# Four reorderings in a two-layer graph attention kernel: the second layer's maximum and its spread, the eighth head's signs and mask product, and one transposed copy

**Profiler page.** One profiled execution on the slowest core, in us unless ns is written; L12 is line 12 of the kernel. 1 busy time (PEld: TensorE's weight loads), 2 busy tenths in 40 slices (PEclk: granted clock), 3 DMA queues, 4 the chain that ended last, 5 costly groups with the idle time before them and its releaser, 6 DMA issues.

```text
span 1232.7 us, 30486 instructions
## 1 busy us (share of the span) xinstructions
PE 1131.1 (92%) x12272; PEld 975.9 (79%) x12464; DVE 951.6 (77%) x2217; ACT 706.4 (57%) x1330; POOL 470.8 (38%) x559
## 2 busy tenths in 40 slices
PE   4668999999999999999999999999999999999876
PEld 2456879788887989888787978888797888878665
DVE  4477878796978879696887879698787969788472
ACT  3546657475575747566565756666574755756210
POOL 2333433443442444444343443434334434423200
PEclk9878999999999999999999999999999999999897
DMA  5010010111110011111001011100101110000000
GB/s 183 19 35 3 18 51 19 36 36 36 35 36 18 20 35 36 35 36 36 18 20 52 19 36 36 36 26 13 50 20 35 36 36 18 3 18 2 5 15 17
DMA packets 27962, 37.99 MB, mean 31 GB/s; under 512 B 1456, under 2 KB 18992, under 8 KB 27824
## 3 DMA queue, kind: packets, MB, share of 16 engines
q1 hardware_dynamic: 27824, 36.05, 9.1%
HBM read 27.66 MB, written 8.39 MB: 29 GB/s over the span
## 4 chain that ended last, share of the span: by engine, by line
PE 69%; DVE 14%; ACT 8%; issue 7%; POOL 1%; DMA 1%; POOLq 0%; ACTq 0%; DVEq 0%
PE b_banks L1109 13%; PE a_o L1093 13%; PE b_banks L1121 9%; PE a_o L1079 7%; PE b_banks L983 4%; PE b_banks L984 4%; PE b_banks L985 4%; DVE weights L771 4%; ACT SIGN L469 3%; PE b_banks L1130 2%; PE a_g L1054 2%; PE a_o L1002 2%; PE b_banks L1054 2%; DVE y_store L716 1%; PE b_banks L975 1%
## 5 line engine op out<-in xcount | busy, mean ns | idle before, releaser
L469 ACT ACTIVATE SIGN<-a_g,NEGR 128x512 int8<-128x512 f32 x512 | 310.0, 695 | 23.8 <-PE a_g L1054 23.8
L1109 PE MATMUL b_banks<-V,weights 128*128 128x129 f32 x2048 | 239.1, 275 | 0.8 <-DVE V L742 0.8
L1109 PEld LDWEIGHTS b_banks<-V,weights 128*128 128x128 f32 x2048 | 237.3, 192 | 3.0 <-issue 1.2
L1093 PE MATMUL a_o<-v_store,HIGH 128*128 128x66 bf16 x2048 | 206.8, 195 | 15.7 <-DVE HIGH L754 15.7
L1093 PE MATMUL a_o<-rest_store,HIGH 128*128 128x66 bf16 x2048 | 206.4, 195 | 0.0
L1093 PE MATMUL a_o<-LOW,HIGH 128*128 128x66 bf16 x2048 | 205.9, 194 | 0.0
L1093 PEld LDWEIGHTS a_o<-LOW,HIGH 128*128 128x128 fp8e4 x2048 | 192.9, 98 | 0.0
L1093 PEld LDWEIGHTS a_o<-rest_store,HIGH 128*128 128x128 fp8e4 x2048 | 192.6, 97 | 0.0
L1093 PEld LDWEIGHTS a_o<-v_store,HIGH 128*128 128x128 fp8e4 x2048 | 191.5, 97 | 0.0
L771 DVE SCALAR_TENSOR_TENSOR weights<-b_banks,SC_b,MASK 128x512 f32<-128x512 f32 x256 | 173.9, 739 | 0.6
L1121 PE MATMUL b_banks<-V,weights 128*128 128x257 f32 x512 | 124.4, 392 | 9.2 <-DVE weights L771 9.2
(11 more groups left out here) (168 smaller groups left out, 2460.7 us busy)
## 6 DMA issues: line engine op xcount, KB each, us to landing
ADJ<-in_adj_dram SPq DMA_DIRECT2D x16, 1024.0 KB, 5.4
X<-in_x_dram SPq DMA_DIRECT2D x16, 512.0 KB, 3.9
out_dram<-OUT SPq DMA_DIRECT2D x16, 512.0 KB, 3.0
V<-in_L_gnn_W_dram SPq DMA_DIRECT2D x2, 512.0 KB, 8.3
WP<-in_L_gnn_W_proj_dram SPq DMA_DIRECT2D x1, 256.0 KB
weights<-in_L_gnn_W_att_dram SPq DMA_DIRECT2D x1, 256.0 KB
weights<-in_L_gnn_att_dst_dram SPq DMA_DIRECT2D x1, 256.0 KB, 8.8
weights<-in_L_gnn_att_src_dram SPq DMA_DIRECT2D x1, 256.0 KB, 8.8
```

The costliest lines, as they stand in the source:

```text
L469: ins = act.activation(SIGN[h % 2][:, b, :], a_g.t[:], ACT.Sign, bias=NEGR[:, b, h:h + 1])
L1093: ins = pe.matmul(bk.t[:, at:at + 2 * C0], HIGH[h % 2][:, j, b * P:(b + 1) * P].bitcast(F8), PARTS[k][:, j, h], start=(j == 0 and k == 0), ...
L1109: ins = pe.matmul(bk.t[:, at:at + F1 + 1], W[(p + h) % 2][:, j, b * P:(b + 1) * P], V1[:, j, h, :], start=(j == 0), stop=(j == NB - 1))
```

**Timings so far.**

| | before |
|---|---|
| median of 3 runs | 1236.52 us (1235.32 to 1239.7) |
| the profiled execution: its time / its span | 1234.78 / 1232.7 us |
| busy, TensorE matmul (PE) | 1131.1 us, 92% |
| busy, VectorE (DVE) | 951.6 us, 77% |
| busy, ScalarE (ACT) | 706.4 us, 57% |
| busy, GpSimd (POOL) | 470.8 us, 38% |
| mean granted TensorE clock | 0.973 |
| chain that ended last | PE 69%, DVE 14%, ACT 8%, issue 7% |

**Computes.**

```python
h = jnp.maximum(_layernorm(x), 0.0)
x = x + L0(h, adj)           # 8 heads: leaky_relu(a_src + a_dst + b), mask, softmax, att @ xh, relu
h = jnp.maximum(_layernorm(x), 0.0)
x = x + L1(adj, h)           # mask = (adj > 0) | eye
# L1:
def gat_layer(x, mask, W, a_src, a_dst, bias, concat):
    xl = (x @ W).reshape(B, N, H, F)
    asrc = jnp.einsum('bnhf,hf->bnh', xl, a_src)
    adst = jnp.einsum('bnhf,hf->bnh', xl, a_dst)
    e = jax.nn.leaky_relu(asrc[:, :, None, :] + adst[:, None, :, :], 0.2)
    attn = jax.nn.softmax(jnp.where(mask[..., None], e, NEG_INF), axis=1)
    out = jnp.einsum('bsdh,bshf->bdhf', attn, xl)
    ...
h = jax.nn.elu(gat_layer(x, mask, W1, att_src1, att_dst1, b1, concat=True))    # 4 heads of 128
h = gat_layer(h, mask, W2, att_src2, att_dst2, b2, concat=False)               # 1 head of 256
```

**Modification.** Calls change places in three of the five programs; no instruction is added, removed or resized.

- ScalarE: the copy of the first transposed half of nx's normalized features (`h_transposed 0`) moves ahead of the ELU's copy `elu_high` of the third head; the signs of the eighth head move ahead of the fourth head's `elu_exp`.
- VectorE: the eighth head's mask product (`weights_a 7`) moves ahead of the fourth head's `elu`; `top_c` and `differences_c` move ahead of `outputs0(na, 1)`.
- TensorE: `spread_top_c` moves ahead of `project0(nx, 0)`.

```diff
@@ -528,18 +528,19 @@   (ScalarE)
                     if A:
                         head_sums(na, h + 1)
                         signs(na, h + 3)
+                    if NX and h == H1 - 1:
+                        h_transposed("a", nx, 0, a_m, 1)
                     if Bt and h >= 1:
                         elu_high(nb, h - 1)
                     if NX and h == 2:
                         normalize("a", nx, X[px], (2, 3))
                 if NX:
-                    h_transposed("a", nx, 0, a_m, 1)
-                if NX:
                     h_transposed("a", nx, 1, a_m, 2)
+                if A:
+                    signs(na, 7)
                 if Bt:
                     elu_exp(nb, 3)
                 if A:
-                    signs(na, 7)
                     head_sums(na, 5)
                     head_sums(na, 6)
                     head_sums(na, 7)
@@ -887,9 +888,10 @@   (VectorE)
                     outputs0(na, 0)
                 if Bt:
                     elu_low(nb, 2)
+                if A:
+                    weights_a(na, 7)
+                if Bt:
                     elu(nb, 3)
-                if A:
-                    weights_a(na, 7)
                 if NX:
                     if not started(nx):
                         fold("a", 0)
@@ -897,11 +899,11 @@
                     bounds("a", nx, a_m, 3)
                 if NX:
                     mask(nx)
-                if A:
-                    outputs0(na, 1)
                 if Bt:
                     top_c(nb)
                     differences_c(nb)
+                if A:
+                    outputs0(na, 1)
                 if NX:
                     scalars("a", nx, a_m, 4, None)
                 if Bt:
@@ -1194,11 +1196,10 @@   (TensorE)
                         project2(nb, b)
                 if NX:
                     transpose_scalars("a", nx, a_m, 3, a_m, 3)
+                if Bt:
+                    spread_top_c(nb)
                 if NX:
                     project0(nx, 0)
-                if Bt:
-                    spread_top_c(nb)
-                if NX:
                     project0(nx, 1)
                 if Bt:
                     spread_gate_c(nb)
```

More of the change, by code:

```diff
@@ L889, in joint @@
                     elu_low(nb, 2)
-                    elu(nb, 3)
                 if A:
                     weights_a(na, 7)
+                if Bt:
+                    elu(nb, 3)
                 if NX:
@@ L1196, in joint @@
                     transpose_scalars("a", nx, a_m, 3, a_m, 3)
-                if NX:
-                    project0(nx, 0)
                 if Bt:
@@ L1201, in joint @@
                 if NX:
+                    project0(nx, 0)
                     project0(nx, 1)
```

**Predicted.** TensorE, 92% busy, was taken to bound the kernel. 11 us from the maximum and 4 kept of the other gains' 12 gave 15 us less than 1236.5; predicted 1222 us, range 1212 to 1234.

**Effect.** The kernel now needs 1.4% less time.

| | before | after |
|---|---|---|
| median of 4 runs | 1238.11 us (1235.32 to 1242.01) | 1220.83 us (1218.16 to 1223.1) |
| ratio, 95% interval | | 0.9857 (0.9818 to 0.9896) |
| the profiled execution: its time / its span | 1234.78 / 1232.7 us | 1218.16 / 1216.0 us |
| busy PE / DVE / ACT / POOL, us | 1131.1 / 951.6 / 706.4 / 470.8 | 1126.2 / 961.6 / 704.9 / 465.8 |

Faster by 17.3 us. The kernel before was timed again beside each set of runs, so its median differs a little from place to place (1236.5 to 1238.1 us). The same instructions ran (30486 in both), so the time came mostly out of waits: of the 16.7 us between the two spans TensorE's waits gave 11.8. The other 4.9 are its own busy time, 2.3 of them behind the 14th gate, where the mean granted clock was 0.90 before and 0.93 after. VectorE is even busy for 10 us longer, for the same work.

A forecast was written before the change was run, and what follows sets the result against it.

The forecast's parts named there:

- the maximum of the last layer and its spread: Second block's joints: both go first, so the gates' spread's 14.2 us wait on TensorE nearly vanishes; 11 us.
- the last weights: End of the second block's chain: they start about 0.7 us sooner in a joint, at 656.71 before the change.
- The second output of the first layer: VectorE's displaced output: it fits the 1.42 us hole in front of the last weights.
- Its two halves: Maximum on VectorE starts 0.5 us or more sooner; its spread on TensorE gains as much again.
- The transposed copy: TensorE's second transposition waits 7.9 us in 16 times for a copy behind the ELU's copy; 5 us comes off.
- the two heads' terms: Transposed copy and eighth head's product: part turns into the projection's wait for GpSimd's low part; 4 of 12 us kept.
- The eighth head's signs and mask product: Product waits 15.7 us in 19 times; signs moved ahead use a 1.53 us hole, about 0.5 us a joint won.
- a late exponential behind the signs: ScalarE: signs that don't fit the hole delay the exponential, then the ELU and GpSimd's 1.65 us low part.
- The other side: Fourth head's ELU a microsecond late in 14 joints, projection waits, second normalization delayed; near 1243 us, chance of slower 0.05.

**Why the prediction was right.**

Forecast: 1222 us, from 15 us less. Measured: 1220.83 us, 17.3 us less, ratio 0.9857 (0.9818 to 0.9896). The profile had three recurring waits of TensorE that the new order could remove; the forecast took one as won in full and the others as mostly given back. That is what happened in sum; for the second part it came about in another way. A joint is one pass of the loop over all engines. Most joints take the same time, 70.80 us before and 69.84 after.

**The main cause is the maximum of the last layer and its spread.** The forecast gave it 11 us, from a wait of 14.2 us for the spread of the gates (the last head's factors, which need the maximum) over the partitions. That wait fell to 3.1 us. With these two moves alone the kernel took 1228.3 for 1236.5 us, 8.2 us less (5.8 to 12.0 by the interval), and a joint 69.96 for 70.80 us; 0.84 us in 14 joints are 11.8 us. The forecast had the last weights 0.7 us sooner in a joint; after the whole change they started 0.82 us sooner, counted from the projection. The second output of the first layer, which had to give way, ended before the last weights could start, as forecast.

**Its two halves aren't equal.** The forecast read them as about 0.5 us each. TensorE's move alone shortened the joint by 0.44 us, VectorE's alone by nothing (70.81 us, 1238.7 against 1237.7 us). Before, the row of the maximum was ready at about 653.5 and its spread began at 654.05, behind a projection: delivering the row sooner could not help while that order stood. With TensorE's order changed the row became the last to come, and VectorE's move brought the other 0.40 us.

**The transposed copy was forecast at 5 us off a wait of 7.9 us.** The wait fell by 4.4 us, but with that move alone the kernel took 1237.8 against 1237.7 us. The 0.5 us reappeared in the first operation of the fourth head's ELU, which grew from 1.00 to 1.50 us beside a sum on GpSimd, and in the wait for the eighth mask product (15.7 to 22.6 us). The step that failed is taking a removed wait for time; the discount that the forecast put on the two heads' terms together covered it.

**The eighth head's signs and mask product.** The forecast kept 4 of 12 us for this and the copy, since the ELU, the low part on GpSimd (the remainder that the ELU's result leaves when it is rounded) and the projection would come later. The three moves together gave 4.1 us (1232.4 for 1236.5), and the projection's wait for the low part rose from 4.0 to 15.6 us. So the net size and the place of the new wait were right. That 4 met 4.1 is partly luck: the forecast counted what recurs in every joint, and the 14 recurring joints gave 0.15 us each, some 2 us; the rest came from the last joints. The cause of the new wait was wrong in the main. The forecast had the ELU held up by a late exponential behind the signs, but after the whole change the exponential came only 0.15 us later, counted from the fourth head's sums, and the ELU 1.22 us. What stood in front of it was the mask product on VectorE, 1.70 us in place of 0.68, because it had moved into the time of GpSimd's residual sum. With that sum put behind GpSimd's last combinations, and the signs still ahead of the exponential, the product took 0.69 us, the ELU came 0.20 us later, the wait all but vanished, and the kernel took 1204.9 us. The same edit without the change cost 7.5 us, so it is this order of the heads that makes it pay.

**The other side came in its first half only.** The forecast's worst case, near 1243 us, had the ELU of the fourth head a microsecond late in each joint, the projection waiting for it, and the displaced output delaying the second normalization. The ELU was late by more than that, 1.22 us, and the projection did wait, 0.76 us in the joint shown. Yet it started 0.22 us earlier than before, since TensorE had saved its own waits on the way and the low part took 1.26 us where it had taken 1.65. The second normalization started 4.29 us after the gates' exponential both before and after, so the displaced output cost nothing.

The parts add up in the joint: 0.84 and 0.15 are 0.99 us, the whole change has 0.96. In the timed ratios they come to 0.9892, against 0.9857 for the whole change, which lies inside the interval of the whole; no gain beyond the parts is shown.

**What to carry to other kernels.**

A wait that recurs in every stage is won only if the thing waited for is the last to come at each later meeting point; follow it past its own wait before counting it. Where two engines both stand in a chain, find which of them comes last: moving the other one alone gave nothing here. When an operation is moved in time on VectorE, look at what GpSimd does in its new place, and again at what GpSimd will do once VectorE's work before it gets faster.

**What the runs showed of the hardware.**

**VectorE and GpSimd exclude each other in some pairs of operations, and the one that starts first wins.** The mask product (two inputs in SBUF) took 0.68 us alone, 1.70 and 1.45 us when GpSimd's operation had started before it, and 2.81 us in the case below; it ended 0.54 to 0.56 us after GpSimd's did in each. The ELU's first operation (one input in SBUF, f32) was held in the same way, 1.00 and 1.50 us in place of 0.43. The other way round, GpSimd's low part took 1.65 in place of 1.27 us behind a mask product. The ELU's next operations, which read one of their two tensors from PSUM, kept their 0.74 to 0.75 us in every trace, also where GpSimd worked beside them. The Trainium skill has this in "SBUF — State Buffer", section "Who interferes with whom": a pair of ports is shared, the first to issue gets it for the whole instruction, and a VectorE instruction needs it in a 2-port mode or with two SBUF inputs. These rows agree.

**A store that lands late costs a joint 1 to 3.5 us.** In the run with the two moves of the maximum alone, one joint was 73.42 us, not 69.96. The output's store took up to 4.9 us to land, where the median is 3.0. GpSimd waited 11.66 us for it, in place of 9.70, so its next sum fell upon the mask product:

```profile
182.93 2.39 POOL L373 TENSOR_TENSOR OUT<-X,b2r 128x1024 f32<-128x1024 f32 x1 [11.66 <-DMA out_dram<-OUT]
183.06 2.81 DVE L754 TENSOR_TENSOR HIGH<-SIGN,MASKT 128x512 int32<-128x512 int32 x1 [1.44 <-ACT SIGN L469]
```

TensorE then idled 1.87 us in one piece, and its granted clock fell. The windows of that stretch (length; busy us of PE, PEld, DVE, ACT, POOL, with the number of instructions; the granted clock; the DMA share and GB/s):

```profile
184.00:186.00 2.00, 2.00 (x10) 1.66 (x9) 2.00 (x2) 2.00 (x4) 1.32 (x1) 1.00 0.01 4
186.00:188.00 2.00, 0.69 (x4) 0.22 (x2) 2.00 (x4) 0.67 (x2) 0.00 (x0) 1.00 0.00 0
188.00:190.00 2.00, 1.44 (x28) 1.17 (x30) 2.00 (x5) 0.67 (x2) 0.74 (x1) 0.98 0.00 0
190.00:192.00 2.00, 2.00 (x41) 2.00 (x40) 2.00 (x4) 2.00 (x5) 1.92 (x2) 0.50 0.03 8
192.00:194.00 2.00, 2.00 (x40) 1.96 (x38) 2.00 (x3) 0.18 (x2) 1.59 (x1) 0.67 0.00 0
194.00:196.00 2.00, 2.00 (x20) 2.00 (x19) 1.93 (x10) 2.00 (x5) 0.00 (x0) 1.00 0.44 113
```

After that gap TensorE worked again, and from about 190.0 the clock stood at 0.50, which is 1.2 GHz, for some 3.4 us, and then at 2.4 GHz again. In another joint of the same run GpSimd waited 11.50 us and TensorE idled 1.71 us in one piece; there the granted clock stayed at 1.00 in all 2 us windows behind it, and the joint was 71.79 us.

Of the nine profiled runs seven have one to three joints that are 1 to 3.5 us longer than the rest, 13 in all among the first 13 distances of each. In every one of them GpSimd waited 10.7 to 11.7 us for the store, and the mask product behind it took 1.8 to 2.9 us; in all other joints the wait was at most 10.0 us. The one after the change is a joint of 71.02 us with a wait of 10.91 us. Why a store lands late is open. The timed runs of one kernel spread over 3 to 9 us, and such joints are the size of that, so the length of the common joint was the better measure for parts worth 2 to 10 us. That they make the spread of the timed runs isn't shown, since only one run of each kernel was profiled.
